# First attention of a decoder layer: value products by key group, 512 columns wide, in one unrolled run of steps

## The diff under test

The loop is gone: 128 units and 9 steps behind them are written out in one run of steps, with the fills placed by tables. Units go by key group: four heads of one sequence, then the same four of the other. The value products are made once for four units, as three 512-column products in place of two smaller ones for each unit. Transposes come three steps behind the scores, evictions one step behind what fills the bank. The weights are split piece by piece, three before the first scores and the others inside the steps. The residual of a pass is added in the next one. Of the cross attention's inputs, the value weight is loaded when that stage begins, and the others once all pieces are split.

```diff
-        qT = split("qT", [P, 2, TP])
+        qT = split("qT", [P, QPG, TP])
+        pT = split("pT", [P, 3, QPG, P])
-        oT = split("oT", [P, 2, TP])
-        pT = split("pT", [P, 2, CW])
+        oT = split("oT", [P, QPG, 2, P])
...
+        split_at = {0: "q1", 3: "p0", 5: "q2", 9: "p1", 13: "q3", 17: "p2", 21: "p3"}
...
+        within = {0: ("q", 0, 3), 1: ("v", 0), 2: ("v", 1), 5: ("v", 2), 10: ("k", 2), 17: ("k", 3),
+                  4: ("q", 1, 0), 6: ("q", 1, 1), 8: ("q", 1, 2), 9: ("q", 1, 3),
+                  12: ("q", 2, 0), 13: ("q", 2, 1), 14: ("q", 2, 2), 16: ("q", 2, 3),
+                  20: ("q", 3, 0), 21: ("q", 3, 1), 22: ("q", 3, 2), 24: ("q", 3, 3)}
+        ahead = {26: ("k", 0), 28: ("q", 0, 0), 29: ("q", 0, 1), 30: ("q", 0, 2)}
...
+        def unit(u):
+            p, r = divmod(u, UNITS)
+            return p, r // (2 * QPG), r // QPG % 2, r % QPG
+        def pv_at(s):
+            G, r = divmod(s - LAG - QPG, QPG)
+            return G if r == 0 and 0 <= G < ALL // QPG else None
+        def proj_at(s):
+            G, i = divmod(s - LAG - QPG - 1, QPG)
+            return (G, i) if 0 <= G < ALL // QPG else None
+        def t_at(s):
+            return s - LAG if 0 <= s - LAG < ALL else None
...
@@ ScalarE @@
+                for s in range(STEPS):
+                    if s >= 1:
+                        if t_at(s - 1) is not None:
+                            high(("t", t_at(s - 1)))
+                        if fill_at(s - 1):
+                            high(fill_at(s - 1))
+                        for name in late_fills_at(s - 1):
+                            high(name)
+                        if s - 1 < ALL:
+                            exponential(s - 1)
+                    if pv_at(s) is not None:
+                        high(("o", pv_at(s), 0))
+                        high(("o", pv_at(s), 1))
+                    if s in split_at:
+                        split_hi(split_at[s])
...
@@ TensorE @@
-                        mm3(pe, bank[n][:, b * S:b * S + S], vg[:, 2 * b, :], pT[:, u % 2, 0:S], True, False)
-                        ins = mm3(pe, bank[n][:, b * S + P:b * S + S], vg[:, 2 * b + 1, :], pT[:, u % 2, S:CW],
-                                  False, True)
...
-                pe.wait_ge(w_lo, W_PARTS)
...
+                def values(G):
+                    p, g, b, _ = unit(G * QPG)
+                    copied(("t", G * QPG + QPG - 1))
...
+                    vg = v[:, :, g * D:(g + 1) * D]
+                    wait_free(("o", G, 0))
+                    mm3(pe, bank["o0"][:], vg[:, 2 * b, :], pT[:, 0, :, :].view("p h q -> p (h q)"), True, True)\
+                        .then_inc(full["o0"], 1)
+                    wait_free(("o", G, 1))
+                    mm3(pe, bank["o1"][:], vg[:, 2 * b, :], pT[:, 1, :, :].view("p h q -> p (h q)"), True, False)
+                    mm3(pe, bank["o1"][:], vg[:, 2 * b + 1, :], pT[:, 2, :, :].view("p h q -> p (h q)"), False, True)\
+                        .then_inc(full["o1"], 1)
...
+                pe.wait_ge(w_lo, 3)
+                waits = {4: "q1", 8: "p0", 12: "q2", 16: "p1", 20: "q3", 24: "p2", 32: "p3"}
+                for s in range(STEPS):
+                    if s in waits:
+                        pe.wait_ge(w_lo, PIECES.index(waits[s]) + 1)
+                    if s < ALL:
+                        scores(s)
+                    proj_now = proj_at(s)
+                    if proj_now and proj_now[1] > 0:
+                        project(*proj_now)
+                    name = fill_at(s)
+                    if name:
...
+                        fill(name)
+                    if proj_now and proj_now[1] == 0:
+                        project(*proj_now)
+                    if pv_at(s) is not None:
+                        values(pv_at(s))
+                    if t_at(s) is not None:
+                        transposes(t_at(s))
+                    for name in late_fills_at(s):
...
+                        fill(name)
...
@@ cross attention @@
+        wv = sb("wv", [P, NG * D])
...
+                sp.dma_start(wv[:], Wv).then_inc(wv_loaded, 16)
                 sp.dma_start(wo[:], Wo.rearrange("(h p) n -> p h n", p=P)).then_inc(wo_loaded, 16)
```

More of the change, by code:

```diff
@@ L83, with __init__, use, bank @@
     pass
+class Banks:
+    def __init__(self):
+        self.uses, self.at = {}, {}
+    def use(self, bank, name):
+        order = self.uses.setdefault(bank, [])
+        order.append(name)
+        self.at[name] = (bank, len(order))
+    def bank(self, name):
+        return self.at[name][0]
+    def count(self, name):
+        return self.at[name][1]
 def self_attention(nc, cm, w_qkv, w_proj):
-    B, S, HID, NT, D, HC = cm.B, cm.S, cm.HID, cm.NT, P, cm.HC
+    S, HID, NT, D, HC = cm.S, cm.HID, cm.NT, P, cm.HC
     NH = w_proj.shape[1]
@@ L95, in self_attention @@
     UNITS = 2 * NH
+    GROUPS = UNITS // QPG
+    ALL = PAIRS * UNITS
     CW = P + 2 * P
+    AFTER = 9
+    LAG = 3
     x_all, ident, bank = cm.x_all, cm.ident, cm.bank
@@ L120, in self_attention @@
         rinv = sb("rinv", [P, 4, 2])
[L121 to L125, removed]
+        ln_stats = sb("ln_stats", [P, TT, 6])
+        ln_mv = sb("ln_mv", [P, TT, 2])
+        ln_var = sb("ln_var", [P, TT])
+        ln_rstd = sb("ln_rstd", [P, TT])
+        minus_half = sb("minus_half", [P, TT])
         with ExitStack() as early:
-            stage = early.enter_context(nc.sbuf_tensor("stage", [P, (NR * D * HC + NH * HID) // 1024, 1024], F32))
+            stage = early.enter_context(nc.sbuf_tensor("stage", [P, 6, 1024], F32))
@@ L137, in self_attention @@
-        parts = [WqkvT[:, :, at] for at in QKV_PARTS] + [WprojT[:, at, :] for at in PROJ_PARTS]
-        W_PARTS = len(parts)
-        staged = [stage[:, i, :].rearrange("p (a b) -> p a b", a=part.hi.shape[1]) for i, part in enumerate(parts)]
+        W4 = QPG * D
+        qkv = [slice(at, at + W4) for at in (K_AT, Q_AT, V_AT, Q_AT + W4, Q_AT + 2 * W4, Q_AT + 3 * W4)]
+        proj = [slice(h, h + QPG) for h in range(0, NH, QPG)]
+        PIECES = ["k", "q0", "v", "q1", "p0", "q2", "p1", "q3", "p2", "p3"]
@@ new lines, in self_attention @@
+        part = {n: WqkvT[:, :, at] for n, at in zip(("k", "q0", "v", "q1", "q2", "q3"), qkv)}
+        part.update({"p%d" % i: WprojT[:, at, :] for i, at in enumerate(proj)})
+        view = {n: w_qkv[:, :, at] for n, at in zip(("k", "q0", "v", "q1", "q2", "q3"), qkv)}
+        view.update({"p%d" % i: w_proj[:, at, :] for i, at in enumerate(proj)})
+        slots = [stage[:, i, :] for i in range(6)] + \
+                [cm.WqT[:].rearrange("p h k -> p (h k)")[:, i * 1024:(i + 1) * 1024] for i in range(4)]
@@ L141, in self_attention @@
+        staged = {n: slots[i].rearrange("p (a b) -> p a b", a=part[n].hi.shape[1]) for i, n in enumerate(PIECES)}
+        split_at = {0: "q1", 3: "p0", 5: "q2", 9: "p1", 13: "q3", 17: "p2", 21: "p3"}
         full = {n: sem("full_" + n) for n in bank}
@@ L143, in self_attention @@
         free = {n: sem("free_" + n) for n in bank}
[L144 to L146 removed]
+        x_loaded, x_rest_loaded = sem("x_loaded"), sem("x_rest_loaded")
+        w_loaded = {n: sem("w_loaded_" + n) for n in PIECES}
         w_hi, w_lo = sem("w_hi"), sem("w_lo")
[L148 to L150 removed]
@@ L164, in self_attention @@
[L164 to L187, removed]
@@ L201, in passes @@
[L201 to L208, removed]
+        ident_made, mask_made, half_made = sem("ident_made"), sem("mask_made"), sem("half_made")
+        stats_done, var_ready, rstd_ready, xn_ready = sem("stats_done"), sem("var_ready"), sem("rstd_ready"), sem("xn_ready")
@@ new lines, in self_attention @@
+        masked_ready, exp_done = sem("masked_ready"), sem("exp_done")
+        rinv_ready, prob_ready = sem("rinv_ready"), sem("prob_ready")
+        y_full, x_updated = [sem("y_full0"), sem("y_full1")], [sem("x_updated0"), sem("x_updated1")]
+        first = [(("xt", 0, 0), "q"), (("xt", 0, 1), "t"), (("k", 0, 0), "o0"), (("q", 0, 0, 0), "o1"),
+                 (("q", 0, 0, 1), "y0"), (("q", 0, 0, 2), "q")]
+        within = {0: ("q", 0, 3), 1: ("v", 0), 2: ("v", 1), 5: ("v", 2), 10: ("k", 2), 17: ("k", 3),
[3 rows of a table added]
@@ new lines, in self_attention, with fill_at, late_fills_at @@
+        ahead = {26: ("k", 0), 28: ("q", 0, 0), 29: ("q", 0, 1), 30: ("q", 0, 2)}
+        def fill_at(s):
+            p, u = divmod(s, UNITS)
+            if p < PAIRS and u in within:
+                return within[u][:1] + (p,) + within[u][1:]
+            if p + 1 < PAIRS and u in ahead:
+                return ahead[u][:1] + (p + 1,) + ahead[u][1:]
+            return None
+        def late_fills_at(s):
+            p, u = divmod(s, UNITS)
+            if s == 2:
+                return [("k", 0, 1)]
+            if p < PAIRS and u == 3:
+                return [("v", p, 3)]
+            if p + 1 < PAIRS and u == 27:
+                return [("k", p + 1, 1)]
+            if p + 1 < PAIRS and u == 24:
```

(287 more changed lines are left out.)

186 lines of the change are left out of this document (28 added, 158 removed).

## What the kernel has to compute

```python
# x: (8, 256, 256); 16 query heads, 4 key/value heads, D = 128
def _L0_attn_ref(x, weight_qkv, weight_proj):        # x is layer-normed
    qkv = jnp.einsum('bsh,ph->bsp', x, weight_qkv).reshape(b, s, NKV, GROUP)
    q = qkv[..., :QPG * D].reshape(b, s, NKV, QPG, D)
    k = qkv[..., QPG * D:(QPG + 1) * D]
    v = qkv[..., (QPG + 1) * D:]
    scores = jnp.einsum('bsgqd,btgd->bgqst', q, k) * scale
    scores = jnp.where(causal, scores, jnp.finfo(scores.dtype).min)
    attn = jax.nn.softmax(scores, axis=-1)
    out = jnp.einsum('bgqst,btgd->bsgqd', attn, v).reshape(b, s, NH * D)
    return jnp.einsum('bse,he->bsh', out, weight_proj)
```

## Baseline

| What | Value |
|---|---|
| time, median of 3 runs | 1061.24 us (1059.11 to 1066.49) |
| profiled execution, its own time | 1061.68 us |
| span of the profile | 1059.8 us |
| busy: PE, DVE, ACT, POOL | 898.9, 563.2, 435.0, 260.3 us |
| first scores of the first attention, last ones | 30.8 and 486.9 us |
| busy from 160 to 260 us: PE, DVE, ACT, POOL | 95.36, 59.18, 59.46, 31.13 us |
| the same from 260 to 360 us | 96.31, 55.12, 53.17, 25.27 us |

### Its profile

The page is one execution under the profiler, slowest core; times in us unless marked ns, Lnnn a source line. Parts: engine busy times, 40 slices in busy tenths (PEclk is TensorE's granted clock), DMA queues, the critical chain, the costliest instruction groups (busy, mean ns, idle before and its releaser), DMA issues. The chain is left out here.

```text
span 1059.8 us, 17723 instructions
## 1 busy us (share of the span) xinstructions
PE 898.9 (85%) x5670; PEld 775.7 (73%) x5671; DVE 563.2 (53%) x1593; ACT 435.0 (41%) x1102; POOL 260.3 (25%) x448
## 2 busy tenths in 40 slices
PE   4799988999899999997878979796661799999990
PEld 3699977998799988997758567583631588888880
DVE  5755645565465655565484746556379223333225
ACT  4465635655466545663343323243061222222220
POOL 0233202322133212322011110101121344444430
PEclk9899999999999999999898989899875799999995
DMA  9100000000000000000160240707094111111117
GB/s 349 60 2 1 2 4 2 1 2 1 4 2 1 2 1 2 2 1 21 60 141 19 65 93 0 158 0 158 21 377 158 30 54 50 54 49 49 49 42 245
DMA packets 45596, 61.85 MB, mean 58 GB/s; under 512 B 3472, under 2 KB 36368, under 8 KB 45392
## 3 DMA queue, kind: packets, MB, share of 16 engines
q1 hardware_dynamic: 39664, 48.58, 15.9%
q0 software_dynamic: 3744, 10.23, 3.1%
q10 hardware_dynamic: 2112, 2.10, 0.6%
HBM read 34.81 MB, written 9.31 MB: 42 GB/s over the span
## 5 line engine op out<-in xcount | busy, mean ns | idle before, releaser
L246 POOL TENSOR_TENSOR prob<-prob,rinv 128x128 f32<-128x128 f32 (+1 forms) x256 | 124.5, 508 | 329.6 <-DVE rinv L312 329.6
L286 ACT ACTIVATE prob<-masked,negmax 128x128 f32<-128x128 f32 (+1 forms) x256 | 114.6, 448 | 182.4 <-DVE negmax L375 182.4
L301 DVE TENSOR_TENSOR pT_lo<-bank_t,pT_hi 128x384 fp32r<-128x384 f32 x128 | 70.7, 553 | 60.3 <-ACT pT_hi L258 60.3
L301 DVE TENSOR_TENSOR qT_lo<-bank_q,qT_hi 128x512 fp32r<-128x512 f32 x64 | 44.2, 691 | 94.4 <-ACT qT_hi L258 94.4
L38 PE MATMUL bank_s<-kT_hi,qT_hi 128*128 128x128 f32 (+1 forms) x256 | 78.1, 305 | 10.5 <-DVE WprojT_lo L332 6.5
L1444 DVE TENSOR_TENSOR f_xT_lo<-bank_o,f_xT_hi 128x256 fp32r<-128x256 f32 x39 | 16.6, 425 | 128.2 <-ACT f_xT_hi L1291 128.2
L375 DVE CUSTOM_DVE_ANT_0 masked<-bank_s,causal 128x128 f32<-128x128 f32 (+1 forms) x256 | 79.0, 346 | 0.0
L38 PE MATMUL bank_o<-pT_hi,v_hi 128*128 128x256 f32 (+1 forms) x256 | 74.9, 293 | 0.5 <-DVE pT_lo L301 0.5
L1589 PE MATMUL bank_y<-f_Wo,f_interT 128*128 x312 | 73.9, 380 | 0.8 <-ACT f_interT L1286 0.8
L38 PE MATMUL bank_y<-WprojT_hi,oT_hi 128*128 128x256 f32 x256 | 72.3, 282 | 0.0
L39 PE MATMUL bank_y<-WprojT_lo,oT_hi 128*128 128x256 f32 x256 | 71.9, 281 | 0.0
(11 more groups left out here) (276 smaller groups left out, 2518.8 us busy)
## 6 DMA issues: line engine op xcount, KB each, us to landing
b_VW_hi<-b_VWs_hi SPq DMA_DIRECT2D x32, 256.0 KB, 4.7
b_VW_lo<-b_VWs_lo SPq DMA_DIRECT2D x32, 256.0 KB, 4.8
f_W_lo<-in_L_ffn_w_kernel_dram SPq DMA_DIRECT2D x16, 512.0 KB, 9.7
f_Wo<-in_L_ffn_wo_kernel_dram SPq DMA_DIRECT2D x8, 512.0 KB, 9.3
stage<-n_L_attn_weight_qkv_dram SPq DMA_DIRECT2D x6, 512.0 KB, 7.7
stage<-_L_attn_weight_proj_dram SPq DMA_DIRECT2D x4, 512.0 KB, 10.8
WqT<-in_L_xattn_Wq_dram SPq DMA_DIRECT2D x1, 2048.0 KB, 20.0
b_wo<-in_L_xattn_Wo_dram SPq DMA_DIRECT2D x1, 2048.0 KB, 8.8
```

The costliest lines, as they stand in the source:

```text
L246: pool.tensor_tensor(prob[:, u % 3, a:b], prob[:, u % 3, a:b], rinv[:, u % 4, i:i + 1].to_broadcast([P, b - a]), ALU.mult)\
L286: act.activation(prob[:, s % 3, a:b], masked[:, s % 2, a:b], ACT.Exp, scale=-1.0, bias=negmax[:, s % 4, i:i + 1], accum_out=rowsum[:, s % ...
L301: dve.tensor_tensor(dst.lo, src, dst.hi.bitcast(F32), ALU.subtract).then_inc(free[n], 1)
```

## A guess before measuring

The prediction took TensorE as the bound of the first attention and summed 1061 - 26 (value products) - 6 (start) - 2 (loop turns) + 4 (new waits and tail) = 1031 us, 1016 to 1046 us eight times in ten.

## Measured

The kernel now needs 4.7% less time.

The changed kernel takes 1013.24 us (median of four, 1011.92 to 1015.31) beside 1063.87 us (1059.11 to 1068.52) for the kernel before: a ratio of 0.9526, 95% interval 0.9475 to 0.9577. On another chip it was 0.9497 (0.9466 to 0.9528). The forecast of 1031 us had the direction and about three fifths of the gain.

A forecast was written before the change was run, and what follows sets the result against it.

The forecast's parts named there:

- What bounds the stage: First attention: TensorE sets the pace, busy 95 to 96% of every 100 us, with VectorE and ScalarE under 60%.
- Value products, 26 us: First attention, four units: nine wide matmuls take 2.07 us instead of 2.88 us, saving 26 us over 32 groups.
- The boundaries between passes: Loop over passes in the first attention: unrolling removes the loop turns, worth perhaps 2 us.
- The new waits, charged with 3 us: Value products wait for the last unit's transposes to be evicted; each group may wait a little, 3 us lost in all.
- The strongest way to no gain: Group evictions come late on ScalarE and VectorE; TensorE waits 1 us more in each of 32 groups, giving 1062 us.
- The longer tail, charged with 1 us: End of the first attention: a longer tail loses 1 us.
- The late load of the cross attention's value weight: Start of the cross attention: loading this weight late should hide behind the layer norm, with no cost charged.
- The start, 6 us: First scores wait for three weight pieces, not all; 6 us of the 6.5 us wait is saved, as splits share engines.

## Afterwards

### Why the prediction was too small

The change takes 50.6 us because TensorE, which bounds the first attention, makes its value products in fewer pieces, hardly stands still any more between the passes, and starts earlier. The two profiles, 47.5 us apart, show it: the scores begin 10.0 us earlier and take 42.0 us less from the first to the last, of which 23.4 us are shorter value products (128 x 0.72 us before, 32 x 2.15 us now) and 14.7 us idle time (19.1 us before, 4.4 us now); 5.4 us are lost again behind the last scores. Put back one at a time in the changed kernel, the value products of 256 and 128 columns cost 21.3 us, passes that run out between pairs of sequences 20.4 us, and the split of all weights before the first scores 11.6 us; all three together gave 1060.88 us, 0.9962 (0.9936 to 0.9989) of the kernel before.

- **What bounds the stage: right.** The prediction took TensorE as the bound and counted how long its instructions hold it. With only the shape of the value products put back the time rose by 21.3 us, and by the traces a group holds the engine 0.60 us longer in the median, 19 us for 32 groups.
- **Value products, 26 us: right mechanism, a little too large.** It priced nine wide products at 2.07 us; they took 2.15 us, mostly since the first of a group holds the engine 0.28 instead of 0.23 us. The narrow ones of four units, priced at 2.88 us, took 2.75 us once they stood behind one another.
- **The boundaries between passes: the step that failed.** The prediction saw a loop in the kernel before and took 2 us for its turns. It never looked at what TensorE does where one pass ends and the next begins. There it waited 16.0 us over the three boundaries: 5.6 us for evictions while a pass ran out, 3.2 us for issue at the loop's head, and 7.2 us for evictions in the first 21 us of the next pass. In the changed kernel its waits from 60 us to the last scores add up to 1.1 us. Eight steps without scores put back between the passes cost 20.4 us, ten times what the prediction had for the passes, and more than the 18 us by which it missed; the old kernel with only its loop written out took 0.9911 (0.9879 to 0.9942) of its time, and 13.3 us of waits for evictions stayed. So what the ends of the passes cost is more than the loop's turns, and making the passes run on takes it away. How much of the 7.2 us went because the passes run on, and how much because fills and evictions have new places, is open: with passes that run out, but the new places, 0.5 us was left at each head.
- **The new waits, charged with 3 us: mostly absent.** In the changed kernel TensorE waited 2.3 us in all from 60 to 440 us, 1.2 us of it behind the last scores, against 15.9 us from 60 to 470 us before. The strongest way to no gain, evictions that come 1 us late in each of 32 groups, didn't happen: scores and a projection lie in between, and from 60 to 440 us the trace lists no value product that waited for its transposes.
- **The longer tail, charged with 1 us: too small.** What follows the last scores takes 17.8 us instead of 12.4 us. The late load of the cross attention's value weight cost nothing that shows: the later stages are 0.8 us shorter.
- **The start, 6 us: half of it missed.** It took the wait and reduced it for the splits that now share engines with the steps. In the trace the scores start 10 us earlier. The sharing costs little: of TensorE's waits between 20 and 60 us, those of 1.6 us for a key and 0.5 us for transposes are there as well with all weights split first, so that only 0.7 and 0.3 us are left to it. It also left the clock out: in the old kernel, behind the wait of 6.5 us, 512-column matmuls started 0.43 us apart instead of 0.23 us up to 34.84 us, about half the rate, the granted level of 1.2 instead of 2.4 GHz, and the granted clock was 0.78 from 30.8 to 40 us. With the weights split first again the time rose by 11.6 us, and TensorE ran at a granted clock of 0.77 from 30.4 to 40 us.

That a 128-column matmul holds the engine nearly as long as one of 256 columns was read from the trace of the kernel before, and holds for two of the three in a unit: 0.11 us each, against 0.12 us at 256 columns. The first of the three held it only 0.06 us (303.33 to 303.39 us). The weight loads of that stretch, too, start 0.11 to 0.12 us apart. The Trainium skill, page "TensorE: Matmul & The Clock Gate", section "Back-to-back issue gap", says that in a stream of weight loads and matmuls the spacing is set by both. The trace agrees in kind; the page's 81 ns for 128 columns is less than the 0.11 us here, and the measured one decides.

What stays open: the last 0.38% (0.11 to 0.64) of the difference, and the exact share of the boundaries. The lag of three steps, the eviction order and the missing loop were not told apart, and the boundaries put back are not the very ones of the old kernel: with all three parts put back the changed kernel took 0.9962 of the old one's time, but the old one with only its loop written out 0.9911.

### What to carry to other kernels

Where one engine bounds a pipelined stage, read its idle time by stretches, with the ends of passes as stretches of their own: an engine that is busy throughout the middle, as TensorE was here, can still wait 16 us around three boundaries. Let the next pass's scores and fills stand between the last steps of the one before, rather than only writing the loop out. And a wait of TensorE can have a second price in the clock behind it, as the waits of 6.5 and 9.7 us had here; it is read from the granted clock of the window that follows.

### What was not expected of the hardware

The clock goes with part of the spread. Thirteen executions of the kernel before on one chip went from 1062.59 us at a mean granted clock of 0.938 to 1069.37 us at 0.934, those of the kernel with all three parts put back from 1059.89 us at 0.943 to 1069.84 us at 0.937, and four of the changed kernel only from 1012.18 us at 0.946 to 1014.29 us at 0.944. The profiled execution of before, 1061.68 us, was one of the shortest, so the two spans differ by 47.5 us, less than the medians on either chip.

In that profile the clock fell to half at two of the three boundaries: 512-column matmuls were 0.43 us apart from 137.43 to 140.42 us, behind a wait of 1.85 us for an eviction, and from 274.22 to 277.21 us, behind one of 1.69 us for issue. The waits alone don't foretell it: behind the waits of 1.86 and 1.87 us for the same eviction at 257 and 377 us such matmuls followed one another at the usual 0.23 us. What decides was not tested.
